# A four-layer transformer stack on one core: score products in row halves, transfers from SBUF to SBUF, and quantised weights built in place

## The diff under test

- Keys, queries, context parts and maxima go from SBUF to SBUF in one transfer; the buffers of keys and queries of the first attention become three; maxima are copied and issued by ScalarE.
- In the second attention the two key heads of a pair lie in two halves of the partitions (0 to 49 and 64 to 113), each with its own matmul; nothing is zero-padded.
- The scales go by DMA into `upw` and `dnw`, VectorE multiplies the quantised values there, and adds low-rank products that TensorE makes in pairs, one in each half.
- The last bf16 parts (`low_p`, `low_n`) and constants move from VectorE to GpSimd; weights and inputs load in smaller pieces, nearly all from SyncE.
- Eleven `keep_busy` calls run two matmuls each on a spare tensor, whose results nobody reads.
- All orders of work are new.

```diff
+HALF = P // 2
+NKQ = 3
+GROUP_OF = (0, 1, 2, 2, 3, 3, 3, 3)
...
-        kz1 = sb("kz1", [P, 2, KV1 // 2, ROWS, P], BF16)
+        kb1 = sb("kb1", [P, KV1 // 2, ROWS, P], BF16)
...
-            def keys_queries_out(r, part):
+            def keys_queries(r, part):
                 sp.wait_ge((kq_high, kq_mid, kq_low)[part], r + 1)
-                sp.dma_start(kq_dram[r, 2 * part:2 * part + 2].rearrange("b (c p) t -> p (b c) t", c=DC), kqp[:, part]).then_inc(kq_out[part], 16)
-
-            def keys_queries_in(r, s):
-                for part in sorted({QUERY_PART[s], KEY_PART[s]}):
-                    sp.wait_ge(kq_out[part], 16 * (r + 1))
-
-                if r >= 2:
-                    sp.wait_ge(far.full, far.at(("A", N0 - 1), r - 2) + 1)
-                to = kq0[r % 2][s * HD0:(s + 1) * HD0].rearrange("p k h t -> p k (h t)")
-                parts = kq_dram[r].rearrange("b (d h) t -> d b (h t)", h=NH0)
-
-                key, query = 2 * KEY_PART[s], 2 * QUERY_PART[s] + 1
-                if key < query:
-                    sp.dma_start(to, parts[:, key:query + 1:query - key]).then_inc(kq_in[r % 2], 16)
-                else:
-                    sp.dma_start(to[:, 0], parts[:, key]).then_inc(kq_in[r % 2], 16)
-                    sp.dma_start(to[:, 1], parts[:, query]).then_inc(kq_in[r % 2], 16)
-
-            def queries_out(r, part):
+
+                if r >= NKQ:
+                    sp.wait_ge(far.full, far.at(("A", N0 - 1), r - NKQ) + 1)
+                for s in range(TERMS):
+                    for side, parts in enumerate((KEY_PART, QUERY_PART)):
+                        if parts[s] == part:
+
+                            to = kq0[r % NKQ][s * HD0:(s + 1) * HD0, side].rearrange("p h t -> p (h t)")
+                            sp.dma_start(to, kqp[:, part, DC * side:DC * (side + 1)].rearrange("p c t -> p (c t)")).then_inc(kq_moved[part], 16)
+
+            def queries(r, part):
                 sp.wait_ge((xq_high, xq_mid, xq_low)[part], r + 1)
-                sp.dma_start(xq_dram[r, part].rearrange("c p t -> p c t"), xqp[:, part]).then_inc(xq_out[part], 16)
-
-            def queries_in(r, s):
-                sp.wait_ge(xq_out[QUERY_PART[s]], 16 * (r + 1))
                 if r >= 2:
                     sp.wait_ge(far.full, far.at(("B", N1 - 1), r - 2) + 1)
-                sp.dma_start(qt1[r % 2][2 * s * HD1:2 * (s + 1) * HD1].rearrange("p h t -> p (h t)"),
-                             xq_dram[r, QUERY_PART[s]].rearrange("c (d h) t -> (c d) (h t)", d=HD1)).then_inc(xq_in[r % 2], 16)
-
-            def maxima_out(s, r):
-                wait_taken(sp, near, ("P" if s == "A" else "N", "mt"), r)
-                sp.dma_start(mx_dram[s][r], mt[s][:]).then_inc(mx_out[s], 16)
-
-            def maxima_in(s, r):
-                sp.wait_ge(mx_out[s], 16 * (r + 1))
-                if r >= 2:
-                    sp.wait_ge(far.full, far.at((s, (N0 if s == "A" else N1) - 1), r - 2) + 1)
-                if s == "A":
-                    to = kq0[r % 2][TERMS * HD0:TERMS * HD0 + 2, 1]
-                else:
-                    to = qt1[r % 2][2 * TERMS * HD1:2 * TERMS * HD1 + 4]
-                sp.dma_start(to.rearrange("p h t -> p (h t)"),
-                             mx_dram[s][r].rearrange("(p k) x -> p (k x)", k=4)).then_inc(mx_in[s][r % 2], 16)
-
-            def context_out(r):
-                sp.wait_ge(ck_low, 1)
-                sp.dma_start(ck_dram.rearrange("e p x -> p e x"), ckp).then_inc(ck_out, 16)
-
-            def context_in(r, half):
+                for s in range(TERMS):
+                    if QUERY_PART[s] == part:
+                        for half in range(2):
+                            first = half * HALF + s * HD1
+                            sp.dma_start(qt1[r % 2][first:first + HD1].rearrange("p h t -> p (h t)"), xqp[:, part, half]).then_inc(xq_moved[part], 16)
...
+            def context_parts(r, half):
                 if half == 0:
-                    sp.wait_ge(kz_zeroed, 3)
-                    sp.wait_ge(ck_out, 16)
+                    sp.wait_ge(kb_ones, 1)
+                    sp.wait_ge(ck_low, 1)
                 for s in range(TERMS):
-                    first = (2 * s + half) * HD1
-                    sp.dma_start(kz1[first:first + HD1, half].rearrange("p u r t -> p (u r t)"),
-                                 ck_dram[KEY_PART[s], half * L // 2:(half + 1) * L // 2].rearrange("(d u) x -> d (u x)", d=HD1)).then_inc(ck_in, 16)
-
-                first = 2 * TERMS * HD1 + 2 * half
-                sp.dma_start(kz1[first:first + 2, half].rearrange("p u r t -> p (u r) t"),
-                             ones[:].broadcast_to([2, KV1 // 2 * ROWS, P])).then_inc(ck_in, 16)
-
-            def rows_in(r):
-                sp.dma_start(x_all[:, 1:ROWS, :], x[1:ROWS].rearrange("r p d -> p r d")).then_inc(x_in, 16)
-                sp.dma_start(ct_all[:, 1:ROWS, :], ctxt[1:ROWS].rearrange("r p t -> p r t")).then_inc(ct_in, 16)
+                    first = half * HALF + s * HD1
+                    sp.dma_start(kb1[first:first + HD1].rearrange("p u r t -> p (u r t)"),
+                                 ckp[half * L // 2:(half + 1) * L // 2, KEY_PART[s]]).then_inc(ck_moved, 16)
...
+            def up_scales_in(r, n):
+
+                if r == 0:
+                    c, part = n // 2, slice(n % 2 * 512, (n % 2 + 1) * 512)
+                    for half in range(2):
+                        sp.dma_start(upw[half * BLOCK:(half + 1) * BLOCK, c, part],
+                                     ups[2 * c + half:2 * c + half + 1, part].broadcast_to([BLOCK, 512])).then_inc(ld_up, 16)
+
+            def down_scales_in(r, n):
+                two = slice(2 * n, 2 * n + 2)
                 for half in range(2):
-                    sp.dma_start(ups_sb[half * BLOCK:(half + 1) * BLOCK, c, :],
-                                 ups[2 * c + half:2 * c + half + 1, :].broadcast_to([BLOCK, H])).then_inc(ld_up, 16)
-
...
+            def low_p(r):
+                pool.wait_ge(kq_mid, r + 1)
+                wait_past(pool, kq_moved[2], KQ_MOVES[2] * r)
+                g.tensor_tensor(kqp[:, 2], heads(kqres[:], P), kqp[:, 1], ALU.subtract).then_inc(kq_low, 1)
...
-            def copy_lora(r, b):
-                act.wait_ge(lora_mm, b + 1)
-                ps_lora = pv.bank(("L", b), 0)
-                if b < N_LORA // 2:
-                    a.activation(upw[:, b // 2, (b % 2) * 512:(b % 2 + 1) * 512], ps_lora[:], ACT.Copy).then_inc(pv.done(("L", b), 0), 1)
-                else:
-                    c = 2 * b - N_LORA
-                    a.activation(dnw[:, c:c + 2, :], heads(ps_lora[:], D), ACT.Copy).then_inc(pv.done(("L", b), 0), 1)
...
+            def copy_maxima(s, to, r):
+                key = (s, "mt")
+                wait_full(act, near, key, r)
+
+                wait_past(act, mx_moved[to], MX_MOVES[to] * r)
+                n = mt[to].shape[0]
+                a.activation(mt[to][:], near.bank(key, r)[0:n, 0:2 * P].bitcast(BF16), ACT.Copy).then_inc(near.done(key, r), 1)
+
+            def maxima(s, r):
+                wait_taken(act, near, ("P" if s == "A" else "N", "mt"), r)
+                buffers = NKQ if s == "A" else 2
+                if r >= buffers:
+                    act.wait_ge(far.full, far.at((s, (N0 if s == "A" else N1) - 1), r - buffers) + 1)
+
+                for n in range(MX_MOVES[s] // 16):
+                    half, part = divmod(n, 2)
+                    row = half * HALF + (TERMS * HD0 if s == "A" else TERMS * HD1) + part
+                    to = kq0[r % NKQ][row:row + 1, 1] if s == "A" else qt1[r % 2][row:row + 1]
+                    act.dma_start(to.rearrange("p h t -> p (h t)"), mt[s][4 * n:4 * n + 4]).then_inc(mx_moved[s], 16)
 
             def tanh(r, k):
...
+            def dequantise(r, b):
+
+                if r == 0:
+                    dn, n = divmod(b, N_LORA // 2)
+                    if n == 0:
+                        dve.wait_ge(ld_dn if dn else ld_up, LD_DN if dn else LD_UP)
+                    q, w = (t[:].rearrange("p c n -> p (c n)")[:, n * 512:(n + 1) * 512] for t in ((dnq_sb, dnw) if dn else (upq_sb, upw)))
+                    v.scalar_tensor_tensor(w, q, -7.5, w, ALU.add, ALU.mult).then_inc(scaled_dn if dn else scaled_up, 1)
+
+            def low_rank_added(r, b):
+                dn, n = divmod(b, N_LORA // 2)
+                w = (dnw if dn else upw)[:].rearrange("p c n -> p (c n)")[:, n * 512:(n + 1) * 512]
+                dve.wait_ge(scaled_dn if dn else scaled_up, n + 1)
+                dve.wait_ge(lora_mm, b + 1)
+                v.tensor_tensor(w, w, pv.bank(("L", b), 0)[:], ALU.add).then_inc(pv.done(("L", b), 0), 1)
+
...
+            def lora(r, pair):
+
+                if pair == 0:
+                    pe.wait_ge(ld_lora, 16 * 8)
+                both = [2 * pair + half for half in range(2)]
+                for b in both:
+                    wait_free(pe, pv, ("L", b), 0)
+                if pair < N_LORA // 4:
```

(363 more changed lines are left out.)

1720 lines of the change are left out of this document (661 added, 1059 removed), and 130 rows, old and new, of tables (FAR, NEAR, PV, WORK).

## The computation

```python
# x: (8, 128, 256), ctx_512: (8, 128, 64), all float32
x = x + L0_xattn(layernorm(x), ctx)   # 16 heads of 16; q = x Wq, k and v = ctx Wkv; causal softmax; Wout
x = x + L0_ffn(layernorm(x))          # 8 experts of width 96, top 2 by a router, silu(gate) * up, down
x = x + L1_xattn(layernorm(x), ctx)   # 32 query heads on 8 key heads of 8, no mask, no weights
x = x + L1_ffn(layernorm(x))          # below
def dequant4bit(q, scale):            # blocks of 64 along the input dimension
    return (q.astype(float32) - 7.5) * repeat(scale, 64, axis=1)
y1 = x1 @ dequant4bit(w_up_q, w_up_scale).T + b_up + x1 @ lora_a @ lora_b       # 256 -> 1024, rank 16
y2 = relu(y1) @ dequant4bit(w_down_q, w_down_scale).T + b_down + relu(y1) @ lora_a2 @ lora_b2
```

## Baseline

| what | before |
|---|---|
| time, median of 3 runs | 325.35 us (324.69 to 328.98) |
| time of the profiled execution, its span | 326.71 us, 324.8 us |
| PE busy | 292.7 us (90%) |
| PE weight loads busy | 230.1 us (71%) |
| DVE busy | 210.2 us (65%) |
| ACT busy | 134.5 us (41%) |
| POOL busy | 102.5 us (32%) |
| DMA | 33464 packets, 26.38 MB, 23428 packets under 512 B |
| mean granted clock of PE | 0.974 |

### Profiler output for the unedited kernel

The page is one execution under the profiler, slowest core; times in us unless marked ns, Lnnn a source line. Parts: engine busy times, 40 slices in busy tenths (PEclk is TensorE's granted clock), DMA queues, the critical chain, the costliest instruction groups (busy, mean ns, idle before and its releaser), DMA issues.

```text
span 324.8 us, 7467 instructions
## 1 busy us (share of the span) xinstructions
PE 292.7 (90%) x2576; PEld 230.1 (71%) x2576; DVE 210.2 (65%) x715; ACT 134.5 (41%) x315; POOL 102.5 (32%) x231
## 2 busy tenths in 40 slices
PE   3489476999689999999998999999999999999985
PEld 2365254896487787767875788878869787687784
DVE  6665926668748887889797867774676473553130
ACT  2141132424333345654454544554354345635621
POOL 2250030536714347304462235235432230021010
PEclk9999997599979999999999999999999999999999
DMA  7997799827530056033033030002003002100000
GB/s 232 224 174 151 205 228 207 186 65 203 118 96 0 3 135 155 19 85 78 1 91 88 23 88 6 4 18 55 26 0 93 21 0 55 41 17 8 16 18 16
DMA packets 33464, 26.38 MB, mean 81 GB/s; under 512 B 23428, under 2 KB 29668, under 8 KB 33332
## 3 DMA queue, kind: packets, MB, share of 16 engines
q1 hardware_dynamic: 31428, 23.12, 29.7%
q10 hardware_dynamic: 2000, 2.79, 2.9%
HBM read 19.51 MB, written 6.36 MB: 80 GB/s over the span
## 4 chain that ended last, share of the span: by engine, by line
PE 83%; DMA 8%; DVE 3%; issue 2%; POOL 1%; ACT 1%; SPq 1%; DVEq 0%; POOLq 0%
PE ps_work L1809 16%; PE ps_work L1949 14%; PE ps_pv L1906 9%; PE ps_work L1989 9%; PE ps_near L1858 5%; PE ps_far L1882 5%; DMA kq<-mxA_dram 3%; PE ps_near L1915 3%; PE ps_work L1838 3%; PE ps_far L1886 3%; DMA mxA_dram<-mtA 2%; PE ps_near L1809 2%; PE ps_near L1865 2%; DMA x_all<-in_x_dram 2%; PE ps_work L1796 2%; PE ps_work L1832 2%
## 5 line engine op out<-in xcount | busy, mean ns | idle before, releaser
L862 ACT ACTIVATE pt<-ps_far 128x512 f32<-128x512 f32 x96 | 55.6, 599 | 54.3 <-PE ps_far L1886 27.6
L1268 DVE TENSOR_REDUCE nmaxN<-ps_near 128x4 f32<-128x512 f32 x64 | 42.8, 684 | 16.1 <-PE ps_near L1858 15.7
L1906 PE MATMUL ps_pv<-pt,va 128*32 128x128 f32 x768 | 35.8, 286 | 0.0
L1264 DVE CUSTOM_DVE_ANT_0 ps_near<-ps_near,maskq 128x128 f32<-128x128 f32 x128 | 32.9, 325 | 4.2 <-PE ps_near L1865 4.2
L669 POOL TENSOR_TENSOR suhid<-suhid,wb 128x256 f32<-128x256 f32 x24 | 19.8, 834 | 38.0 <-DVE suhid L1386 20.1
L1989 PE MATMUL ps_work<-xht,upw 128*128 128x128 f32 x256 | 31.3, 277 | 0.5 <-ACT xht L871 0.5
L1989 PEld LDWEIGHTS ps_work<-xht,upw 128*128 128x128 f32 x256 | 29.8, 192 | 1.4 <-ACT xht L871 0.9
L1809 PE MATMUL ps_work<-dnw,ups_sb 128*128 128x256 f32 x128 | 29.2, 381 | 1.7 <-issue 1.7
L1949 PE MATMUL ps_work<-xht,wg_sb 128*128 128x128 f32 x192 | 28.0, 292 | 0.0
L1906 PEld LDWEIGHTS ps_pv<-pt,va 128*32 128x32 f32 x768 | 17.1, 110 | 14.9 <-issue 11.2
L702 POOL TENSOR_SCALAR_AFFINE_SELECT pt<-pt 128x512 f32<-128x512 f32 x32 | 20.0, 637 | 24.2 <-ACT pt L862 24.1
(11 more groups left out here) (146 smaller groups left out, 509.3 us busy)
## 6 DMA issues: line engine op xcount, KB each, us to landing
kq<-kq_dram SPq DMA_DIRECT2D x32, 128.0 KB, 3.5
kq_dram<-kqp SPq DMA_DIRECT2D x24, 128.0 KB, 2.7
qt<-xq_dram SPq DMA_DIRECT2D x48, 64.0 KB, 2.2
kq<-kq_dram SPq DMA_DIRECT2D x32, 64.0 KB, 2.9
xq_dram<-xqp SPq DMA_DIRECT2D x24, 64.0 KB, 1.7
upq_sb<-in_upq_dram SPq DMA_DIRECT2D x1, 1024.0 KB, 5.3
ups_sb<-in_ups_dram SPq DMA_DIRECT2D x4, 256.0 KB, 4.5
dns_sb<-in_dns_dram SPq DMA_DIRECT2D x2, 512.0 KB, 7.6
```

Of the source, the lines that this page charges most:

```text
L862: a.activation(pt_of(key, r)[:], heads(far.bank(key, r)[:], P), ACT.Exp, scale=float(HD0 if s == "A" else HD1) ** -0.5).then_inc(exp_ready, 1)
L1264: last = v.tensor_tensor_reduce(out=src[:, j * P:(j + 1) * P], in0=src[:, j * P:(j + 1) * P], in1=maskq[:], op0=ALU.add, op1=ALU.max, scal ...
L1268: v.tensor_reduce(dst, src, AX_X, ALU.max, negate=True).then_inc(near.done(key, r), 1)
L1906: last = m.matmul(pv.bank(use, r)[j * PVW:(j + 1) * PVW, (k % 4) * P:(k % 4 + 1) * P], value, pt_of(key, r)[:, j, :], start=True, stop=Tru ...
```

## On the chip

Slower: a run takes 7.4% more time than it did.

| what | before | after |
|---|---|---|
| median time | 327.17 us (4 runs, 324.69 to 330.1) | 354.94 us (4 runs, 348.57 to 358.96) |
| ratio, 95% interval | | 1.0736 (1.0514 to 1.0957) |
| time of the profiled execution, its span | 326.71 us, 324.8 us | 348.57 us, 346.9 us |
| PE busy | 292.7 us | 288.3 us |
| PE idle in the span | 32.1 us | 58.6 us |

The change made the kernel 7% slower. In the two profiled executions TensorE has 4.4 us less to do and idles 26.5 us more; the difference is the 22.1 us between the spans.

A forecast was written before the change was run, and what follows sets the result against it. The prediction took TensorE to bound the kernel from 100 us on, with another stage in the first 60 us. Its terms summed as 325 - 13 - 2 + 3 - 9 - 4 = 300 us, range 285 to 314.

The forecast's parts named there:

- split score matmuls: Second attention, unshifted and shifted scores: two halves of the array rows run together, saving 13 us of 16.
- paired low-rank products: Low-rank products on TensorE: making them in pairs saves some 2 us more.
- maxima in one transfer: Maxima of the first two rows, before in two chained transfers through DRAM: 9 us saved.
- the rest of the front: The first stretch of the kernel, apart from the maxima: 4 us saved.
- fillers: Eleven pairs of filler matmuls on TensorE: cost 5 us if none hides in idle time, counted as 3.
- The strongest way to the other side: Halves do not overlap, late scales and weights cost some 15 us, fillers on path: about 333 us; slower given 0.03.

## Review

### Why the prediction was wrong

The forecast was 300 us, from 325: 13 us from split score matmuls, 2 from paired low-rank products, 9 from maxima in one transfer, 4 from the rest of the front, less 3 for fillers. Measured was a kernel 7% slower (ratio 1.0736, 1.0514 to 1.0957). The 9 and the 4 were estimates of mine, and no run shows either as time saved: the maxima of row 0 took 4.2 us in place of 9.4, TensorE's idle time in the first 100 us was only 2.5 us less than before in the run without the part transfers of the later rows, and that the granted clock at 50 to 60 us went from 0.64 to 0.81 was not shown to save anything.

**The main cause.** The transfers that put key and query parts in place, one direct transfer for each term, are handed out one after the other by SyncE at 0.60 us, 24 for a row, 14.5 us against 7.6 us before by the medians of the rows. TensorE waited for them 23.2 us in all and had not waited for such a part before. With the 132 of them that belong to the later rows left out, and TensorE still waiting until the parts were made, the kernel took 322.3 us in place of 350.35: 28 us, more than the whole loss. With all 132 issues kept but an eighth or a sixteenth of their bytes it took 347.7 us. So it is the issues with the latency behind them that cost the time; the bytes make about a tenth of it by these means, which is within the noise. The two runs do not part the issue (0.6 us each, 12 in a row) from the latency behind the last one (some 2 us), nor from the fixed order of TensorE's work, which places the scores close behind. No run handed a part of these transfers to a second engine, or moved the scores back, so how much either would save is open.

**The step that failed** was that the sum has no cost for the direct transfers of keys and queries. I counted hops, one from SBUF to SBUF where the way through DRAM has two, and took a shorter path for a quicker one. What mattered was SyncE's list: three writes and then eight or six reads became twelve and twelve direct transfers, each 0.2 us dearer. The count was there to be read, in the loops over terms and halves in the diff, and the old price in the trace of the kernel before (0.35 to 0.42 us an issue); but at that price 24 issues make only 9.1 us. The dearer issue is the larger part, and the old trace gave only a hint of it: its two transfers of ones from SBUF to SBUF took 0.67 and 0.80 us to issue. A burst of 8 us for the queries of a row then stood in six rows behind the last use of the buffer two rows before (SyncE waited 74.4 us for it in all, against 1.6 us in the kernel before), and TensorE's order places the scores near behind the burst. I had put all of this at nothing, without a price.

**That hop.** Sending the queries of the second attention through DRAM again, nine issues, took 374.98 us. That does not show the hop itself to be worth 25 us: the reads of that run wrote a part to all of its terms at once and landed 4.5 to 6.9 us after a row's last issue, against 2.2 us at the median for the reads of the kernel before and 2.3 to 2.7 us for the direct transfers. The old detour with its old reads was not put back.

**The strongest way to the other side** named the halves not overlapping, fillers, and scales and weights coming late from one queue. The direction came true by neither. (By the terms of the forecast that case adds up to 328 to 330 us, not 333: 325 less 2, 9 and 4, with 15 for the late weights and 3 to 5 for fillers.) In the kernel after, two 50x512 matmuls, one in each half of the rows, take 0.39 us together, and before one 100x512 took 0.38 us:

```profile
197.87 0.39 PE L1819 MATMUL ps_far<-qt,kb 50*128 50x512 bf16 x2
```
```profile
178.16 0.38 PE L1882 MATMUL ps_far<-qt,kz 100*128 100x512 bf16 x1
```

One 50x512 matmul of that line took 0.386 us at the median, so two in different halves ran at once here. And with the loads in the pieces and queues of before the kernel took 354.5 us, no less than 350.35: late scales were not the cause, although SyncE issued nearly without a gap from 9.8 to 80.4 us and the chain went through most of it.

**The savings on TensorE's path** were right in kind and near in size. For the parts of the sum each matmul is counted here by the time with which it extends TensorE's busy time beyond the ones before it. The two groups of scores fell from 31.9 to 22.1 us, 9.8 us where 13 were forecast; the low-rank products from 9.4 to 4.4 us, 5 where 2 were; and the 22 fillers took 5.5 us where I counted 3. That is 9.3 us of the 12. The unchanged rest of TensorE's work then took 4.9 us more, from a cause that is not shown, so that its busy time fell by only 4.4 us in all (292.7 to 288.3). With the transfers of the later rows left out the rest was as before, and the busy time fell by 11.0 us (to 281.7), although only 14 of the 22 fillers are in that trace.

What did not come is the front and the rest. In that same run TensorE still idles 39.0 of 320.7 us, against 32.1 us before: 22.9 in the first 100 us, against 25.4 before, so of the 13 us that I gave to the front some 2.5 were there; and 16.1 us behind that, against 6.8. With loads as before and the context parts in their own tensor as well, still with those transfers left out, the kernel took 325.9 us, ratio 0.9993 (0.9932 to 1.0054). Why the new order idles 9 us more behind 100 us even then was not settled; the largest of these waits, for the maxima of the second attention, is 2.2 us in all.

**The maxima** went as forecast on their own row: from the first issue to the first scores that use them 4.2 us pass in row 0, where it took 9.4 us with two transfers in a row, and TensorE's wait for those of the first attention fell from 7.6 to 1.6 us (4.3 us with the part transfers of the later rows left out). The gain was lost in the same stretch: TensorE was busy 69.3 of the first 100 us after, 74.6 before.

**The free buffer** was a rival that I held for some time. A third buffer for the queries gave 345.06 us (ratio 1.0573, 1.0488 to 1.0658), some 5 us; the burst then lies behind the making of the parts and not behind the buffer.

### What to carry to other kernels

Price a transfer by three things: its issues on the engine that hands them out, in order (here 12 in 7.96 us), the latency behind the last (here landing 2.3 to 2.7 us after the start of its issue), and then its bytes (here an eighth and a sixteenth of them took 2.7 us off 350.35, within the noise); a path with a hop less can be longer if it needs more issues, or dearer ones (here 14.5 us of issues a row against 7.6). Where an engine's list is served in order, write down the issues per row before and after, times the cost of an issue of the same form, and ask what stands right before the first and right behind the last of them. When an experiment puts an old path back, check that its transfers have the old form too. And before crediting a gain in busy time to a kernel that follows fixed orders, ask which waits had been hidden by the work that is taken out.

### What the runs showed of the hardware that was not expected

- The median issue of the direct transfers of parts and maxima took 0.58 to 0.61 us from SyncE or ScalarE, whether they moved 64, 32 or 4 KB (the context parts 0.67 us), and 0.35 to 0.42 us for the writes to and reads from DRAM of the kernel before. In the run with queries through DRAM the reads that write a part to all of its terms took 0.62 us at the median, and in the kernel after loads of scales from DRAM 0.60 us and of low-rank factors 0.42 us, so it is not DRAM or SBUF alone that sets it. What does was not tested.
- Cutting the bytes of 132 transfers to an eighth and a sixteenth moved the time from 350.35 to 347.7 us, within the intervals, and left the median issue at 0.59 and 0.63 us. In the kernel after, the 0.61 us of an issue of queries are time in which SyncE did not start the next one, and they are not the time to landing: that came 2.3 to 2.7 us after the start of a row's last issue, some 1.8 us behind its end.
- Reads from DRAM that write a part to all of its terms at once (one, two or three of them) landed 4.5 to 6.9 us after a row's last issue; the reads of the kernel before, one term each, landed 2.2 us after their issue at the median.
- The DMA engines had a mean busy share of 0.11 behind 100 us while TensorE waited 13.8 us for query transfers: here the low share said nothing on whether transfers came in time.
